# x for the first chunk of the last layer: plain loads and an addition on VectorE in place of accumulating transfers

**Profiler page.** One profiled execution on the slowest core, in us unless ns is written; L12 is line 12 of the kernel. 1 busy time (PEld: TensorE's weight loads), 2 busy tenths in 40 slices (PEclk: granted clock), 3 DMA queues, 4 the chain that ended last, 5 costly groups with the idle time before them and its releaser, 6 DMA issues.

```text
span 498.5 us, 6635 instructions
## 1 busy us (share of the span) xinstructions
PE 481.7 (97%) x2119; PEld 377.0 (76%) x2119; DVE 351.4 (71%) x493; ACT 246.3 (49%) x388; POOL 90.8 (18%) x157
## 2 busy tenths in 40 slices
PE   5999999999996999999999999999999999999997
PEld 2466777878885888888888888887877777776785
DVE  6889887557766987555667765448888868647685
ACT  3687786776696565551132222116684434344431
POOL 3664530021512040000000000002500200510300
PEclk8899999999998999999999999999999999999999
DMA  8967568999999665655664566747991796999944
GB/s 262 366 207 285 194 205 251 313 334 273 226 223 317 222 205 179 216 193 171 206 212 170 190 210 194 241 134 171 204 259 49 188 257 225 221 239 324 275 96 153
DMA packets 45687, 110.40 MB, mean 221 GB/s; under 512 B 4192, under 2 KB 6240, under 8 KB 45664
## 3 DMA queue, kind: packets, MB, share of 16 engines
q1 hardware_dynamic: 38992, 97.27, 59.8%
q0 software_dynamic: 6528, 12.58, 14.2%
q10 hardware_dynamic: 144, 0.26, 0.1%
HBM read 105.91 MB, written 4.19 MB: 221 GB/s over the span
## 4 chain that ended last, share of the span: by engine, by line
PE 84%; DMA 5%; DVE 3%; ACT 1%; issue 1%; SPq 0%; ACTq 0%; DVEq 0%
PE bank L1338 56%; PE bank L1423 26%; DMA stage_t<-in_adj_t 3%; PE bank L1309 2%; DMA stage_a<-in_adj_t 2%; DVE w_lo L898 1%; ACT w_hi L605 1%; PE bank L1298 1%; DVE stage_t L903 0%; DVE stage_t L839 0%; DVE x_sb L907 0%; ACT w_hi L554 0%; ACT stage_a L561 0%; DVE w_lo L818 0%; DVE x_sb L1286 0%
## 5 line engine op out<-in xcount | busy, mean ns | idle before, releaser
L1338 PE MATMUL bank<-moving,w_hi 128*128 (+1 forms) x768 | 260.6, 393 | 4.7 <-DVE w_lo L818 4.1
L1338 PE MATMUL bank<-moving,w_lo 128*128 (+1 forms) x512 | 200.6, 392 | 0.0
L1338 PEld LDWEIGHTS bank<-moving,w_hi 128*128 128x128 f32 x768 | 144.8, 189 | 38.1 <-DVE w_lo L818 4.5
L1423 PE MATMUL bank<-w_hi,moving 128*128 128x512 f32 x448 | 140.1, 394 | 2.6 <-DVE w_lo L898 2.6
L818 DVE TENSOR_TENSOR w_lo<-stage_t,w_hi 128x640 fp32r<-128x640 f32 (+3 forms) x78 | 78.7, 1009 | 83.4 <-ACT w_hi L554 83.0
L554 ACT ACTIVATE w_hi<-stage_t 128x640 fp32r<-128x640 f32 (+2 forms) x79 | 69.8, 884 | 128.0 <-PE bank L1338 123.0
L1338 PEld LDWEIGHTS bank<-moving,w_lo 128*128 128x128 f32 x512 | 96.6, 189 | 19.2
L1423 PEld LDWEIGHTS bank<-w_hi,moving 128*128 128x128 f32 x448 | 81.1, 188 | 25.9 <-DVE w_lo L898 7.3
L1423 PE MATMUL bank<-w_lo,moving 128*128 128x512 f32 x224 | 87.6, 391 | 0.0
L605 ACT ACTIVATE w_hi<-stage_a 128x1024 fp32r<-128x1024 f32 x28 | 29.7, 1061 | 50.0 <-PE bank L1423 35.9
L898 DVE TENSOR_TENSOR w_lo<-stage_a,w_hi 128x1024 fp32r<-128x1024 f32 x28 | 34.3, 1226 | 26.4 <-ACT w_hi L605 26.2
(11 more groups left out here) (107 smaller groups left out, 364.9 us busy)
## 6 DMA issues: line engine op xcount, KB each, us to landing
stage_t<-in_adj_t SPq DMA_DIRECT2D x40, 512.0 KB, 3.7
stage_a<-in_adj SPq DMA_DIRECT2D x32, 512.0 KB, 4.8
stage_a<-in_adj_t SPq DMA_DIRECT2D x28, 512.0 KB, 7.6
stage_t<-in_adj_t SPq DMA_DIRECT2D x32, 320.0 KB, 4.8
stage_a<-in_adj SPq DMA_DIRECT2D x16, 448.0 KB, 5.6
stage_t<-in_adj_t SPq DMA_DIRECT2D x16, 384.0 KB, 5.0
stage_a<-in_adj SPq DMA_DIRECT2D x16, 384.0 KB, 4.9
stage_t<-in_adj_t POOLq DMA_DIRECT2D x12, 512.0 KB, 10.0
```

What stands on the lines that cost most here:

```text
L1338: mm = nc.tensor.matmul(bank[:, t % BANKS, :], w[:, i * P:(i + 1) * P], mov, start=(first and m == 0), stop=(last and m == len(passes) - 1))
L1423: mm = nc.tensor.matmul(bank[:, 2 * (u % 4) + m, :], w, mov, start=(k == 0 and i == 0), stop=(k == 7 and i == 2))
```

**Old kernel.**

| | us |
|---|---|
| median of 3 runs | 500.71 |
| lowest and highest run | 499.37, 500.9 |
| the profiled execution, device time | 500.26 |
| the profiled execution, span | 498.5 |
| TensorE matmuls busy | 481.7 (97%) |
| VectorE busy | 351.4 (71%) |
| ScalarE busy | 246.3 (49%) |
| GpSimd busy | 90.8 (18%) |

**Reference program.**

```python
h = jnp.maximum(_layernorm(x, axis=-1), 0.0)
x = x + _L0_gnn_ref(h, adj, ...)      # quantised layer: adj @ quantised support
h = jnp.maximum(_layernorm(x, axis=-1), 0.0)
x = x + _L1_gnn_ref(h, adj, adj)
return x

# in _L1_gnn_ref(x, Coefficient2, A)
adj = adjacent_mat((A_c + A_c.T) * 0.5)   # + I, scaled on both sides by deg ** -0.5
y = Coefficient2 @ adj
y = y @ x
```

**Modification.** The four accumulating transfers of x leave GpSimd's queue. In their place SyncE issues four plain loads of x, of 512 KB each, into parts of x_sb that are free by then, ahead of the loads of the "a1" block that unit 8 uses. VectorE adds them to the four finished quarters, one behind each of the four splits of unit 9. The stores of these quarters wait for the additions, and the loads of x for the second half move: they are issued between and behind these stores.

```diff
         x_11, x_12, x_21, x_22 = x_sb[:, 0:2, :], x_sb[:, 4:6, :], x_sb[:, 14:16, :], wgt[:, 2:4, :]
+        early_11, early_12, early_22, early_21 = x_sb[:, 10:12, :], x_sb[:, 12:14, :], x_sb[:, 14:16, :], x_sb[:, 6:8, :]
...
 SyncE
-            sp.wait_ge(side_lo, 2 * X22 + 2)
-            sp.dma_start(x_22, turned_rows(x_t, 1, 1, 1)).then_inc(x_t_loaded[3], 16)
-            sp.dma_start(x_21, turned_rows(x_t, 1, 0, 1)).then_inc(x_t_loaded[2], 16)
             for p in range(PAIRS):
                 sp.wait_ge(block_lo, 6 * PAIRS + p + 1)
                 load_pair("a2", 0, 1, 1, p)
+            sp.wait_ge(side_lo, 2 * SIDES)
+            for i, (buffer, d_half, i_half) in enumerate(((early_22, 1, 1), (early_12, 0, 1), (early_11, 0, 0),
+                                                          (early_21, 1, 0))):
+                sp.dma_start(buffer, turned_rows(x_t, d_half, i_half, 0)).then_inc(x_t_early[i], 16)
             for p in range(PAIRS):
                 sp.wait_ge(block_lo, 7 * PAIRS + p + 1)
                 load_pair("a1", 0, 0, 1, p)
-            sp.wait_ge(merged, 6)
-            sp.dma_start(x_12, turned_rows(x_t, 0, 1, 1)).then_inc(x_t_loaded[1], 16)
             for p in range(PAIRS):
                 sp.wait_ge(block_lo, 9 * PAIRS + p + 1)
                 load_pair("a2", 1, 1, 1, p)
-            sp.wait_ge(x_added[0], 16)
+            sp.wait_ge(merged, 8)
             sp.dma_start(turned_rows(out_t, 1, 1, 0), kept_5[0]).then_inc(stored_first, 16)
-            sp.wait_ge(x_added[1], 16)
+            sp.dma_start(x_12, turned_rows(x_t, 0, 1, 1)).then_inc(x_t_loaded[1], 16)
+            sp.wait_ge(merged, 9)
+            store_quarter(kept_3[0], 0, 1, 0)
+            sp.wait_ge(merged, 10)
             store_quarter(kept_11[0], 0, 0, 0)
-            sp.wait_ge(x_added[2], 16)
-            store_quarter(kept_3[0], 0, 1, 0)
-            sp.wait_ge(x_added[3], 16)
+            sp.wait_ge(merged, 11)
             store_quarter(kept_7[0], 1, 0, 0)
+            sp.dma_start(x_22, turned_rows(x_t, 1, 1, 1)).then_inc(x_t_loaded[3], 16)
             sp.wait_ge(stored_first, 16)
             sp.dma_start(x_11, turned_rows(x_t, 0, 0, 1)).then_inc(x_t_loaded[0], 16)
+            sp.dma_start(x_21, turned_rows(x_t, 1, 0, 1)).then_inc(x_t_loaded[2], 16)
...
 GpSimd
-            def add_x_to(buffer, d_half, i_half, i):
-                pool.dma_start(buffer, turned_rows(x_t, d_half, i_half, 0), accum_op=ALU.add).then_inc(x_added[i], 16)
...
-            pool.wait_ge(merged, 4)
-            add_x_to(kept_5[0], 1, 1, 0)
-            pool.wait_ge(merged, 5)
-            add_x_to(kept_11[0], 0, 0, 1)
-            pool.wait_ge(merged, 6)
-            add_x_to(kept_3[0], 0, 1, 2)
-            pool.wait_ge(merged, 7)
-            add_x_to(kept_7[0], 1, 0, 3)
...
 ScalarE
                     if p == 1 and u == 10:
+                        act.wait_ge(merged, 11)
                         keep_unit(9, kept_7[1])
...
 VectorE
-            for p in range(PAIRS):
-                block_lo_pair(9, p)
+            block_lo_pair(9, 0)
+            dve.wait_ge(merged, 7)
+            dve.wait_ge(x_t_early[0], 16)
+            merge(kept_5[0], kept_5[0], early_22, ALU.add)
+            block_lo_pair(9, 1)
+            dve.wait_ge(x_t_early[1], 16)
+            merge(kept_3[0], kept_3[0], early_12, ALU.add)
+            block_lo_pair(9, 2)
+            dve.wait_ge(x_t_early[2], 16)
+            merge(kept_11[0], kept_11[0], early_11, ALU.add)
+            block_lo_pair(9, 3)
+            dve.wait_ge(x_t_early[3], 16)
+            merge(kept_7[0], kept_7[0], early_21, ALU.add)
             for p in range(PAIRS):
                 block_lo_pair(10, p)
                 sum_pair(p)
```

More of the change, by code:

```diff
@@ L173, in quantised_gnn_block @@
         unit_copied, merged, last_done = (sem(s) for s in ("unit_copied", "merged", "last_done"))
-        x_added = [sem(f"x_added{i}") for i in range(4)]
+        x_t_early = [sem(f"x_t_early{i}") for i in range(4)]
         x_t_loaded = [sem(f"x_t_loaded{i}") for i in range(4)]
@@ L360, in _ @@
                 load_pair("a2", 1, 0, 1, p)
-            sp.wait_ge(merged, 14)
+            sp.wait_ge(merged, 18)
             store_quarter(kept_5[1], 1, 1, 1)
-            sp.wait_ge(merged, 15)
+            sp.wait_ge(merged, 19)
             store_quarter(kept_11[1], 0, 0, 1)
-            sp.wait_ge(merged, 16)
+            sp.wait_ge(merged, 20)
             store_quarter(kept_3[1], 0, 1, 1)
-            sp.wait_ge(merged, 18)
+            sp.wait_ge(merged, 22)
             sp.dma_start(turned_rows(out_t, 1, 0, 1, 0), kept_7[1][:, 0, :]).then_inc(stored, 16)
@@ L741, in _ @@
                     if p == 1 and u == 10:
+                        act.wait_ge(merged, 11)
                         keep_unit(9, kept_7[1])
-            act.wait_ge(merged, 19)
+            act.wait_ge(merged, 23)
             act.dma_start(turned_rows(out_t, 1, 0, 1, 1), kept_7[1][:, 1, :]).then_inc(stored_last, 16)
@@ L1254, in _ @@
             block_lo_pair(11, 2)
-            dve.wait_ge(merged, 8)
+            dve.wait_ge(merged, 12)
             dve.wait_ge(x_t_loaded[1], 16)
@@ L1266, in _ @@
             dve.wait_ge(unit_copied, 6)
-            dve.wait_ge(merged, 11)
+            dve.wait_ge(merged, 15)
             merge(kept_7[1], kept_6[1], kept_7[1], ALU.add)
@@ L1273, in _ @@
             block_lo_pair(13, 0)
-            dve.wait_ge(merged, 13)
+            dve.wait_ge(merged, 17)
             merge(kept_5[1], kept_5[1], kept_7[1], ALU.add)
@@ L1282, in _ @@
             merge(kept_7[1], kept_7[1], x_21, ALU.subtract)
-            dve.wait_ge(merged, 17)
+            dve.wait_ge(merged, 21)
             for m in range(2):
```

**Effect.** The kernel now needs 0.85% more time.

The change makes the kernel slower, by about 0.85%. Over 18 runs the median is 504.78 us (501.38 to 508.19), against 500.53 us for the kernel before (18 runs, 496.61 to 503.19): a ratio of 1.0085 with a 95% interval of 1.0059 to 1.0111. The profiled execution took 504.88 us with a span of 503.1 us, against 500.26 and 498.5 us before.

A forecast was written before the change was run, and what follows sets the result against it. The prediction took TensorE to bound the kernel where the change acts, with losses of 1.15 and 1.04 us nearly all that could be won. It summed 500.7 - 1.0 - 0.3 = 499.4 us, range 498.0 to 501.2 us.

The forecast's parts named there:

- The step that failed: Before unit 8: the four early loads, 2 MB, cost nothing, as the block sum at 420.12 us has over 9 us.
- the engines carry less: After the split begun at 409.57 us: DMA engines carry less than before, since two late loads of x moved back.
- The wait in the eleventh unit: TensorE's wait for a block load issued at 443.17 us vanishes once the accumulating transfers of x go: about -1.0 us.
- the four additions fit into VectorE's idle time: Unit 9: an addition, about 1.22 us, fits behind each split and costs nothing; VectorE idles 1.59 us before a split.
- The gain of 0.3 us: Stretch from 423 to 434 us: one plain load of x beside the slow block load leaves, so only -0.3 us.
- The rival: The 2 MB delay unit 8's block loads, sums 2 to 3 us late, wait at 432 us grows: 501.7 us; slower: 0.12.

The follow-up runs named there:

- the loads alone: The kernel before plus four plain 512 KB loads of x that nothing reads, at the early loads' place, accumulating transfers kept: 504.69 us, ratio 1.0117.

**Why the prediction was wrong.**

**The main cause.** The prediction was 499.4 us, 1.3 us less than before; the kernel went from 500.53 to 504.78 us instead. Four loads of x, 2 MB, stand in SyncE's order ahead of the loads of the block of unit 8 (the ninth of the 14 units of the last product). The first of those block loads landed 10.6 us after its issue instead of 3.9 us. A sum on VectorE for unit 8 waited 4.5 us for it, and behind that sum stands the split (the making of w_lo) that the last matmuls of unit 7 need, so TensorE waited 4.96 us; then it ran 12 matmuls at half clock, 5.3 us instead of 2.8 us. With the four loads moved behind the block loads, and all the rest of the change in place, the kernel took 499.41 us, 1.0008 of the kernel before (0.9978 to 1.0038); with the four loads added to the kernel before, and nothing else but waits that guard their buffers, it took 1.0117 of it (1.0085 to 1.0149).

**The step that failed** was the one that made the early loads free: that they were issued "once the split that began at 409.57 us has ended", that the DMA engines would carry less by then, and that "the block sum at 420.12 us" (the sum for unit 8, in the trace of the kernel before) "has over 9 us". That the engines carry less held: from 410 to 414 us they moved 192 and 180 GB/s in two windows, where it had been 406 and 396. But the nine microseconds were counted for the loads of x, and the sum doesn't wait for x. It waits for a block load that was issued at 413.55 us and took 3.9 us, so it had under 3 us to spare, and in these runs each load issued ahead of it on the same queue took from that. What the runs showed in its place is about 1.4 us of delay for each 512 KB in front: 4.9 us from issue to landing with none of the four ahead, 8.1 us with two, 10.6 us with four. The sum came 4.6 us late.

The Trainium skill, in "DMA: Bandwidth & Descriptors", section "Queues, rings and completion order", says that on each DMA engine descriptors are consumed in ring order, though a later one may finish its write before an earlier one. The trace of the change agrees: the four loads of x and the block load behind them landed in the order of their issue, one each 1.3 us. With the loads of x issued behind the four block loads, and so only after the first of these had landed, that one took 4.9 us.

**What was right.** The wait in the eleventh unit (unit 10) did go, as forecast with -1.0 us: it was 1.04 us before, and in the trace of the change TensorE runs from 438.31 us for 61 us without a break, past that unit to its last matmul. The same stretch shows that the four additions fit into VectorE's idle time. The gain of 0.3 us that was forecast for the wait at 432 us, ahead of the third of the four pairs of unit 8, did not show by itself: with the early loads moved behind the block loads that wait was 1.38 us, where it had been 1.15 us.

**The rival was named, but too small and too unlikely.** The prediction had the mechanism, the 2 MB holding back the block loads issued after them, as the strongest way to a slower kernel, with a delay of 2 to 3 us, 501.7 us, and a chance of 0.12 for any slower kernel. The wait for the last pair of unit 7 grew by 4.6 us (0.39 to 4.96 us), and the price of the low clock, 2.3 us, was not in the sum at all. The old wait in unit 8, which this rival let grow, shrank from 1.15 to 0.35 us. Put together from the two traces: -1.04 us in the eleventh unit, -0.80 us at the wait in unit 8, +4.57 us at the wait for the last pair of unit 7, +2.33 us by the clock (the three pairs behind that wait took 10.82 us instead of 8.49 us) and -0.47 us in the 22 pairs that follow (61.13 us of matmuls instead of 61.60 us, which is 432.17 to 494.81 us without the 1.04 us of waits; why is open) give +4.6 us, and the spans differ by 4.6 us (503.1 - 498.5).

**What the version without the fault is worth.** With the early loads behind the block loads, the waits of TensorE from 380 us on are 1.7 us in all instead of 2.6 us, so about 0.9 us is to be had in that one execution. The times (499.41 against 499.37 us) are too coarse to show it. And there may be a smaller fault of the same kind, still in this version, which no run tests by itself: the stores and loads of x that the change moved back are issued ahead of the loads of unit 12's block. The last of these loads took 12.9 us before, 16.3 us with the change and 18.4 us in this version. TensorE did not wait for it in these three, but it did in two other kernels that have these stores and loads at the same place: 1.00 us with two of the four early loads ahead of the block loads (the load took 19.8 us), and 0.63 us with the change as it is and 20 matmuls added on TensorE (19.5 us). The sum of the prediction has no term for this.

**What to carry to other kernels.**

Before a transfer is moved earlier, look at what is issued behind it on the same queue, and at the slack of that (the time from its landing to its first use), not at the slack of the transfer itself. A load that nobody needs soon belongs behind the loads that somebody needs next, even if its own buffers are free much earlier. And where TensorE is the bound, count a new wait of some microseconds at its length plus what the clock costs behind it: here 5.0 us and 2.3 us.

Whether the same 2 MB on another queue would have held the block loads back less was not tried. In the kernel before, the fourth load of unit 8's block took 7.2 us beside accumulating transfers from GpSimd's queue, where the three loads before it took 3.5 to 3.9 us, so another queue is not shown to be free.

**What the runs showed that I had not expected.**

The granted clock fell to 0.50 behind a wait of 1.94 us (with two loads ahead) and behind one of 3.87 us (the loads alone), as behind the one of 4.96 us; it stayed at 1.00 when 20 matmuls filled most of the wait, and behind shorter waits of 1.15 us (the kernel before), 1.38 us (the loads moved behind) and 1.75 us (with the 20 matmuls added). After 4.96 us the clock was low when work began again, but after 3.87 us it fell only when work had been going on for over a microsecond: the matmuls restart at 426.39 us at the full pace and are slow from 427.89 us on.

A gain from one wait can be taken back by the next: with the clock held up by the 20 matmuls, TensorE came earlier to the third pair of unit 8. Its split stands on VectorE behind the sum for the fourth pair, which waits for the last load of the block, and so the wait grew from 0.35 to 1.75 us. There a gain was worth only what the loads behind it allowed.
